# Two attention layers on one chip: the first maxima of the second attention and one feed-forward gate placed inside the last unit of the first, in other PSUM banks

**Profiler page.** The page is one execution under the profiler, slowest core; times in us unless marked ns, Lnnn a source line. Parts: engine busy times, 40 slices in busy tenths (PEclk is TensorE's granted clock), DMA queues, the critical chain, the costliest instruction groups (busy, mean ns, idle before and its releaser), DMA issues.

```text
span 374.7 us, 8167 instructions; the slowest of 8 cores (371.6 to 374.7 us)
## 1 busy us (share of the span) xinstructions
PE 350.4 (94%) x2784; PEld 198.9 (53%) x2784; DVE 261.2 (70%) x722; ACT 273.3 (73%) x626; POOL 207.6 (55%) x316
## 2 busy tenths in 40 slices
PE   6779999999999999998977999999999999999995
PEld 5356666656667666665544433223334236666663
DVE  3689665766565767666597988889998316666666
ACT  3699989889897999998745675675775765565562
POOL 3798888887899585688370438030000005556551
PEclk9999999999999999999999999999999999999999
DMA  5645554444344433234000002310101000001000
GB/s 117 228 112 148 139 141 118 107 111 133 87 106 106 97 100 87 54 81 94 3 1 2 0 16 42 50 23 16 29 15 30 15 2 2 1 2 30 1 2 28
DMA packets 26185, 23.18 MB, mean 62 GB/s; under 512 B 13728, under 2 KB 20128, under 8 KB 26144
## 3 DMA queue, kind: packets, MB, share of 16 engines
q1 hardware_dynamic: 25712, 22.27, 23.9%
q10 hardware_dynamic: 432, 0.39, 0.6%
HBM read 7.71 MB, written 0.52 MB: 22 GB/s over the span
## 4 chain that ended last, share of the span: by engine, by line
PE 67%; DVE 16%; ACT 6%; DMA 3%; POOL 3%; issue 3%; ACTq 0%; DVEq 0%
PE psum L1164 11%; PE psum L900 8%; PE psum L1704 7%; PE psum L888 7%; DVE at_neg_max L1905 6%; PE psum L1674 6%; PE psum L1175 6%; PE psum L869 5%; PE psum L835 4%; PE psum L1691 4%; DVE psum L1063 3%; PE psum L849 3%; ACT at_prob L979 3%; ACT at_probT L990 2%; DMA loaded_qk<-in_qk 2%
## 5 line engine op out<-in xcount | busy, mean ns | idle before, releaser
L1905 DVE TENSOR_REDUCE at_neg_max<-psum 128x1 f32<-128x512 f32 x128 | 83.1, 685 | 12.6 <-PE psum L1674 12.3
L1858 ACT ACTIVATE at_probT<-psum 128x1024 f32<-128x1024 f32 x64 | 62.9, 1022 | 30.0 <-PE psum L1691 29.8
L1063 DVE CUSTOM_DVE_ANT_0 psum<-psum,causal 128x512 f32<-128x512 f32 (+3 forms) x128 | 59.0, 523 | 30.2 <-PE psum L869 30.2
L1077 POOL TENSOR_SCALAR at_prob<-at_prob,at_inv_total 128x128 f32<-128x128 f32 (+1 forms) x124 | 63.9, 535 | 26.2 <-DVE at_inv_total L1070 26.2
L979 ACT ACTIVATE at_prob<-psum,at_neg_max 128x512 f32<-128x512 f32 (+3 forms) x128 | 66.8, 543 | 10.8 <-DVE at_neg_max L1063 10.6
L1232 POOL TENSOR_TENSOR hidden_lo<-product,hidden_hi 128x512 f16<-128x512 f32 x33 | 37.7, 1159 | 38.1 <-ACT hidden_hi L1221 37.7
L1674 PE MATMUL psum<-keys,qT 128*128 128x512 f16 x128 | 45.3, 383 | 5.4 <-DVE at_neg_max L1905 3.8
L990 ACT ACTIVATE at_probT<-psum 128x512 f32<-128x512 f32 (+3 forms) x128 | 45.6, 451 | 0.5
L888 PE MATMUL psum<-ident,at_prob 128*128 128x128 f32 x320 | 41.2, 276 | 2.3 <-POOL at_prob L1077 2.3
L869 PE MATMUL psum<-at_key,at_query 128*128 128x128 f16 (+7 forms) x256 | 40.9, 299 | 0.3 <-ACT at_prob L979 0.2
L900 PE MATMUL psum<-at_probT,at_val 128*64 128x512 f32 (+3 forms) x256 | 38.0, 439 | 1.2 <-ACT at_probT L990 0.9
(11 more groups left out here) (240 smaller groups left out, 768.2 us busy)
## 6 DMA issues: line engine op xcount, KB each, us to landing
at_key<-at_halves SPq DMA_DIRECT2D x60, 128.0 KB, 2.3
at_query<-at_halves SPq DMA_DIRECT2D x60, 64.0 KB, 2.0
loaded_moe<-in_moe SPq DMA_DIRECT2D x4, 512.0 KB, 4.3
loaded_moe_down<-in_moe_down SPq DMA_DIRECT2D x2, 512.0 KB, 3.8
keys<-in_keys SPq DMA_DIRECT2D x4, 256.0 KB, 3.4
loaded_qk<-in_qk SPq DMA_DIRECT2D x3, 256.0 KB, 7.9
loaded_v<-in_v SPq DMA_DIRECT2D x1, 512.0 KB, 5.8
loaded_w<-in_w SPq DMA_DIRECT2D x1, 512.0 KB, 7.8
```

Of the source, the lines that this page charges most:

```text
L1063: op = dve.tensor_tensor_reduce(out=self.place[i], in0=self.place[i], in1=mask, scale=-1.0, scalar=-MASKED, op0=ALU.add, op1=ALU.min, accu ...
L1077: op = eng.tensor_scalar(prob, prob, self.inv_total[j][:, i:i + 1], 1.0, ALU.mult, ALU.mult)
L1858: act.activation(self.probT[group % 2][:, s, 2 * half:2 * half + 2, :].rearrange("p k t -> p (k t)"), self.s_bank[half], ACT.Exp, scale=RO ...
L1905: dve.tensor_reduce(self.neg_max[group % 2][:, t, s:s + 1], self.max_bank[n % 2], AX_X, ALU.max, negate=True).then_inc(self.max_done, 1)
```

**Old kernel.**

| | value |
|---|---|
| time, median of 3 runs (lowest, highest) | 375.49 us (375.37, 375.6) |
| time of the profiled execution | 376.49 us |
| its span on the slowest core (all cores) | 374.7 us (371.6 to 374.7) |
| mean granted TensorE clock | 1.000 on seven cores, 0.997 on core 2 |
| TensorE matmul busy | 350.4 us (94%) |
| VectorE busy | 261.2 us (70%) |
| ScalarE busy | 273.3 us (73%) |
| GpSimd busy | 207.6 us (55%) |
| share of the chain that ended last | TensorE 67%, VectorE 16%, ScalarE 6%, DMA 3%, GpSimd 3% |
| the maximum reductions, L1905 | 128, 685 ns each, 83.1 us in all |

**Task.**

```python
xn = _layernorm(x)
x = x + attention0(xn, Q, K, V, W) + ffn0(xn, w_gate, w_up, w_down)      # causal, 16 heads; silu(gate) * up, 384 hidden
xn = _layernorm(x)
x = x + attention1(xn, Wq, Wv, Wo, bo) + experts(xn, router_w, ...)      # 16 heads, rotated queries; 8 experts of 256

# attention1, x is one of two sequences of a core
q = rotate((x @ Wq.T)); k_pos = cos + rotate_half(1) * sin               # keys depend on position alone
attn = softmax(q @ k_pos.T * scale)                                      # needs a maximum for each row and head
out = (attn @ (x @ Wv.T)) @ Wo.T + bo
```

**Patch.**

- In the last unit of the first attention, TensorE computes the first gate of sequence 1's feed-forward (in bank 0) ahead of `weigh_values`, and the first three maximum products (in banks 2, 3 and 4) between the turns and `project_values`; the fourth follows `tensor_turn_last`, in bank 2.
- ScalarE takes that gate's tanh ahead of `y_high` and its half ahead of the next `qk_high` place, in the same unit.
- VectorE reduces maxima 0 to 3 ahead of `add(last - 1)`. The other gates and ups use other banks and stand in another order with the maxima.
- The lead becomes ten maxima instead of seven; the first three steps of the second attention have four maxima instead of five, and the heads are packed after maxima 4, 11, 15 and 19 instead of 4, 8, 12 and 18.

```diff
-        c.ffn0 = Gated(..., gate=(2, 3, 5), up=(0, 4, 2), out=(1,),
+        c.ffn0 = Gated(..., gate=(0, 3, 2), up=(5, 4, 3), out=(1,),
...
             at0.tensor_turn_last(pe)
+            at1.tensor_maxima(pe, 3, 4)
             at0.project_out(pe, at0.last - 1)
-            pe.wait_ge(at0.exp_done, 3 * 2 * UNITS)
-            ffn.tensor_gate_up(pe, 0, 0)
-
-            w.wait_constants(pe)
+
+            pe.wait_ge(at0.pT_copied, 3 * 2 * UNITS - 2)
+            ffn.tensor_gate_up(pe, 0, 0, (1,))
+
             pe.wait_ge(at0.pT_copied, 3 * 2 * UNITS)
-            at1.tensor_maxima(pe, 0, 2)
+            at1.tensor_maxima(pe, 4, 6)
+
+            pe.wait_ge(at1.max_done, 4)
             ffn.tensor_gate_up(pe, 0, 1)
-            at1.tensor_maxima(pe, 2, 4)
-
-            pe.wait_ge(ffn.gate_taken, 1)
-            ffn.tensor_gate_up(pe, 0, 2)
-            at1.tensor_maxima(pe, 4, 6)
+            at1.tensor_maxima(pe, 6, 7)
+            ffn.tensor_gate_up(pe, 0, 2, (0,))
+
+            pe.wait_ge(ffn.gate_taken, 2)
+            ffn.tensor_gate_up(pe, 0, 2, (1,))
+            at1.tensor_maxima(pe, 7, 9)
             at0.weigh_values(pe, at0.last)
-            at1.tensor_maxima(pe, 6, at1.AHEAD)
+            at1.tensor_maxima(pe, 9, at1.AHEAD)
             at1.tensor(pe)
...
             at0.scalar_turn_last(act)
-            ffn.scalar_tanh(act, 0, 0)
             ffn.scalar_tanh(act, 0, 1)
...
+            at1.vector_maxima(dve, range(0, 4))
             at0.add(dve, at0.last - 1)
-            at1.vector_maxima(dve, range(0, 4))
+            at1.vector_maxima(dve, range(4, 6))
             ffn.vector_multiply(dve, 0, 0)
-            at1.vector_maxima(dve, range(4, 6))
+            at1.vector_maxima(dve, range(6, 8))
             ffn.vector_multiply(dve, 0, 1)
             ffn.vector_multiply(dve, 0, 2)
+            at1.vector_maxima(dve, range(8, 9))
             at0.y_low(dve, at0.last)
-            at1.vector_maxima(dve, range(6, at1.AHEAD))
+            at1.vector_maxima(dve, range(9, at1.AHEAD))
             at1.vector(dve)
...
             self.c.beside.tensor(pe, u, 0)
+            if u == UNITS - 1:
+                pe.wait_ge(self.lo_done, 2 * UNITS - 2)
+                self.c.ffn0.tensor_gate_up(pe, 0, 0, (0,))
             if exists(unit - 1):
                 self.weigh_values(pe, unit - 1)
...
                 self.turn(pe, unit, 0, k)
+            if u == UNITS - 1:
+                self.c.weights.wait_constants(pe)
+                pe.wait_ge(self.exp_done, 3 * 2 * UNITS)
+                self.c.attention1.tensor_maxima(pe, 0, 3)
...
                 self.exponentials(act, unit, 1, k)
+            if u == UNITS - 1:
+                self.c.ffn0.scalar_curve(act, 0, 0)
             if exists(unit - 1):
                 self.y_high(act, unit - 1)
             for k in range(len(self.TURNS)):
                 self.copy_turned(act, unit, 0, k)
+            if u == UNITS - 1:
+                self.c.ffn0.scalar_half(act, 0, 0)
...
     def scalar_tanh(self, act, u, k):
+        self.scalar_curve(act, u, k)
+        self.scalar_half(act, u, k)
+
+    def scalar_curve(self, act, u, k):
         act.wait_ge(self.gate_ready, self.n_hid * u + k + 1)
         act.activation(self.c.act_gate[k][:, :], self.gate[k], ACT.Tanh, scale=0.5)
+
+    def scalar_half(self, act, u, k):
         act.activation(self.c.product[k][:, :], self.gate[k], ACT.Copy, scale=0.5).then_inc(self.gate_taken, 1)
...
-    AHEAD = 7
-    STEPS = (5, 5, 5, 5, 5, 5, 4, 4, 4, 4, 4, 4, 4, 4, 4, 4)
+    AHEAD = 10
+    STEPS = (4, 4, 4, 5, 5, 5, 4, 4, 4, 4, 4, 4, 4, 4, 4, 4)
...
-    PACK_HEADS = (4, 8, 12, 18)
+    PACK_HEADS = (4, 11, 15, 19)
...
+        self.first_max_bank = [c.banks(n) for n in (2, 3, 4, 2)]
...
-        wait(pe, self.max_done, n - 1)
-        pe.matmul(self.max_bank[n % 2], ...
+        if n >= len(self.first_max_bank) - 1:
+            wait(pe, self.max_done, n - 1)
+        pe.matmul(self.bank_of(n), ...
...
+    def bank_of(self, n):
+        return self.first_max_bank[n] if n < len(self.first_max_bank) else self.max_bank[n % 2]
```

More of the change, by code:

```diff
@@ L142, in build @@
         c.norm1 = Norm(nc, c, ctx, "norm1", (7, 0), newton=4)
-        c.ffn0 = Gated(nc, c, ctx, "ffn0", 1, c.ffn, c.ffn_down, NHID, gate=(2, 3, 5), up=(0, 4, 2), out=(1,),
+        c.ffn0 = Gated(nc, c, ctx, "ffn0", 1, c.ffn, c.ffn_down, NHID, gate=(0, 3, 2), up=(5, 4, 3), out=(1,),
                        first_batch=1)
@@ L1154, in __init__, with tensor_gate_up @@
         self.gate_taken, self.curve_raised = map(sem, ("gate_taken", "curve_raised"))
-    def tensor_gate_up(self, pe, u, k):
+    def tensor_gate_up(self, pe, u, k, parts=range(2)):
         c, b, e = self.c, self.first_batch + u // self.n_experts, u % self.n_experts
         x = [c.xT[n][:, b * SEQ:(b + 1) * SEQ] for n in range(2)]
-        for m, (bank, ready, emptied) in enumerate(((self.gate[k], self.gate_ready, self.gated_done),
-                                                    (self.up[k], self.up_ready, self.product_done))):
+        both = ((self.gate[k], self.gate_ready, self.gated_done), (self.up[k], self.up_ready, self.product_done))
+        for m in parts:
+            bank, ready, emptied = both[m]
             wait(pe, emptied, self.n_hid * (u - 1) + k + 1)
@@ L1671, in max_scores @@
             pe.wait_ge(self.queries_turned, 16 * NB * (b + 1))
-        wait(pe, self.max_done, n - 1)
-        pe.matmul(self.max_bank[n % 2], self.qT[b][:, g, t * P:(t + 1) * P], self.c.keys[:, s, 0, :],
+        if n >= len(self.first_max_bank) - 1:
+            wait(pe, self.max_done, n - 1)
+        pe.matmul(self.bank_of(n), self.qT[b][:, g, t * P:(t + 1) * P], self.c.keys[:, s, 0, :],
                   start=True, stop=True).then_inc(self.max_scored, 1)
@@ L1904, in maxima @@
         dve.wait_ge(self.max_scored, n + 1)
-        dve.tensor_reduce(self.neg_max[group % 2][:, t, s:s + 1], self.max_bank[n % 2], AX_X, ALU.max, negate=True
+        dve.tensor_reduce(self.neg_max[group % 2][:, t, s:s + 1], self.bank_of(n), AX_X, ALU.max, negate=True
                           ).then_inc(self.max_done, 1)
```

**Predicted.** VectorE's maxima were taken to pace the kernel from 183 us on. Fewer maxima save 1.3 and 0.65 us, less 0.2 (late start) and 0.3 (TensorE): 375.5 - 1.5 = 374.0 us, 8 times in 10 between 373.0 and 375.2 us.

**Effect.** About level: a run takes 0.33% less time than it did.

The changed kernel took 374.24 us (median of 6 runs, 374.07 to 374.86) where the kernel before took 375.55 us (375.19 to 376.13): ratio 0.9967, 95% interval 0.9957 to 0.9978, that is 1.31 us or 0.35% faster. A second, longer comparison gave 374.02 against 375.80 us, ratio 0.9957 (0.9942 to 0.9972).

The account below looks back on a forecast made before the run.

Parts of the forecast that it names:

- VectorE paces, and its lead is bought from idle time: From 183 us VectorE's maxima set the pace; four reductions (2.6 us) fit into 3.5 us of its idle time before.
- the third multiplication barely moves: Last unit, first attention: first gate reaches GpSimd some 3 us earlier, but the other two still follow one after the other.
- the same or 0.2 us later: Last unit of the first attention: its weighing and its addition at 193.71 us stay put, or come 0.2 us later.
- TensorE as the limit: Deduction of 0.3 us from the shorter steps' gain, for places where TensorE then limits, the warming products among them.
- The strongest way to the other side: Reordered gates and later packing delay last unit's projection and step 1 by about 1.5 us: near 375.9 us; slower overall 0.07.

**Why the prediction was right, and which of its terms were wrong.**

**What happened.** In this change one feed-forward gate and four of the second attention's row maxima move into the last unit of the first attention, and the maxima's lead grows from seven to ten. It gains 1.85 us on every core that keeps the full TensorE clock (the 24th exponential of the second attention ends 64.02 us behind an unchanged point in the last unit, the start of the first attention's third last addition, instead of 65.87 us), by moving work into idle time of the last unit. Distances below are measured from that point; places such as "near 190 us" count from the start of a core's span. Nearly half is the first feed-forward gate. The gate moved alone, with maxima and lead as before, gained 0.85 us; the changed kernel with only the gate put back lost 0.87 us. The rest, 1.0 us, is the maxima: with the early maxima and gate but the old lead of seven the gain was 1.22 us, so by difference the four early maxima give 0.37 us beside the gate and the three further ones 0.63 us. The lead of ten and the shorter steps without the early placement gained nothing (65.90 us against 65.87).

**The time and the direction held.** I forecast 374.0 us, a gain of 1.5 us; measured was 374.24 us, 1.31 us faster (ratio 0.9967, 0.9957 to 0.9978). That the number came so close is in part luck. The 1.5 us were to come from the maxima and their lead alone; these gave 0.99 us (the changed kernel with the gate put back, 64.88 us). The gate, put at nothing, gave 0.87 us, and the clock, which had no term, took some of it back.

**"VectorE paces, and its lead is bought from idle time" held.** TensorE's 0.92 us of idle time ahead of the weighing fell to 0.27, the 0.55 us ahead of the value projection and VectorE's 2.71 us ahead of its addition vanished, and four maxima were done when that addition started.

**The failed step: "the third multiplication barely moves", and with it no gain from the gate.** VectorE's third multiplication waits for the third of three gates that GpSimd works through, 1.9 us each. In the kernel before this chain began with the first gate 11.33 us behind the unchanged point and ended at 17.19 us. Taking the first gate out of it leaves two, and these begin when the second gate arrives. With the gate moved alone ScalarE had it ready at 12.31 instead of 12.96 us, since three products of 0.22 us have left TensorE's list ahead of it, and GpSimd took it up at 12.40 instead of 13.28 us, no longer busy with the first. So the third multiplication started 0.85 us earlier (16.37 against 17.22 us), and everything behind it followed. In the whole change it started 0.65 us earlier (16.57 us), with one more product of maxima ahead of it on TensorE. I had the 6.6 us that GpSimd waited for the first gate in hand and didn't follow the chain of three to its end.

**The terms.** The second of the three additions, ahead of which the four reductions stand, came 0.21 us later (9.72 against 9.51 us), as forecast. The last addition of the first attention came 0.44 us earlier, where I had put "the same or 0.2 us later": the third multiplication ahead of it came 0.65 us earlier, less 0.22 us for the reductions now between the two. With the gate put back it came 0.43 us later. From there to the feed-forward's addition the two fewer maxima gave 1.19 us (8.41 us before, 7.22 after), where I had 1.3. The next step gave 0.22 us; I had 0.65, less 0.3 for TensorE as the limit. Sum 1.85 against 1.5 us: the missed gate (0.87 us) was worth more than what the maxima and their lead fell short (0.99 against 1.5 us).

**What the sum left out: the clock.** The forecast had no term for cores that lose the full clock. The change leaves pauses of 1.07 and 0.81 us of TensorE close together in the first step of the second attention; three of 16 profiled cores of the changed kernel then had a stretch at a granted clock of 0.50 from about 190 us, and were 0.94 us later behind it; none of eight before. Mean clocks under 0.9965 were seen on 0.34 to 0.44 of its cores, 0.13 of those of before; with the pauses filled by products whose results go unused it was 0.17, and no profiled core fell near 190 us. Part of that share is not the change's: three further profiled cores of the changed kernel fell at 19 to 20 us, far ahead of anything that the change touches. The time is that of the slowest of eight cores: averaged over the second comparison, the slowest core gained 1.57 us (374.12 to 372.55 us) and the cores with a mean clock of 0.9965 or more 1.87 us (372.94 to 371.07 us). So the clock took back about 0.3 us, an estimate that is not clear of the scatter between runs. That the first comparison shows 1.31 and the second 1.78 us is within their intervals. The clock had two levels, 1.0 and 0.50 of full speed, on every profiled core. The Trainium skill, TensorE: Matmul & The Clock Gate, section "What's actually happening", gives two states as well, 2.4 GHz and 1.2 GHz; the traces agree in the number of levels and in their ratio.

**The strongest way to the other side didn't come.** I had feared that the reordered gates and the later packing of the second head would hold up the last projection by 1.5 us; the addition that waits for it came 0.44 us earlier. The later packing was also in the run with the longer lead and the shorter steps alone, which lost nothing by the 24th exponential.

**What stays open.** Filling the two pauses with twelve and eight small products kept the clock near 190 us but made the kernel no faster (374.77 against 374.02 us): a DMA transpose of maxima landed after 3.96 to 5.05 us instead of 2.5, the gain at the 24th exponential shrank to a median of 0.79 us, and a load of instructions fell into the same stretch, 3 to 4 us earlier than in the changed kernel. That the load delays the transpose was not tried by itself. Open too is which pauses bring the clock down. With the longer lead alone a single pause of 1.67 us went ahead of the fall on four of eight cores, and with the early placement but the old lead one of 1.83 us on three of eight; the kernel before has pauses of 1.47 and 1.16 us, 3.5 us apart, and none of its eight profiled cores fell.

**What to carry to other kernels.**

A longer lead is worth only the idle time in which it is built: ask for each added piece of work which wait it stands in, and follow every engine that waits for the moved work to the end of its own queue (three gates in a row on GpSimd here), since that is where a small move may pay most. Where a change empties TensorE shortly ahead of dense work, look at the granted clock of every core, not of one. And compare traces from a point that the change doesn't touch: there the cores at full clock agreed within 0.05 us on a gain of 1.85 us, which two comparisons of times gave as 1.31 and 1.78 us.

**What the runs showed of the hardware that was not expected.**

- Behind two pauses of 1.07 and 0.81 us the clock fell on some cores and not on others, with the same work: TensorE busy for 1.04 and 1.09 of 2 us in a row, then 0.50 for dense work (1.72 us of full speed lost between 188 and 194 us).
- Such a stretch cost 0.94 us in the changed kernel and 1.64 us where the kernel with the early placement and the lead of before met it some 4 us later, at about 193 us.
- With twenty small products added to TensorE in idle time, a load of instructions some 40 us later came 3 to 4 us earlier, and a transpose of 2.5 us in the same stretch took 3.96 to 5.05 us; that the one delays the other is not shown.
